# An attention and expert kernel: first-lot projections in fp32 from the loaded weights, two sets of second-stage moments, and bf16 bias sums

**Profiler page.** The page is one execution under the profiler, slowest core; times in us unless marked ns, Lnnn a source line. Parts: engine busy times, 40 slices in busy tenths (PEclk is TensorE's granted clock), DMA queues, the critical chain, the costliest instruction groups (busy, mean ns, idle before and its releaser), DMA issues.

```text
span 324.5 us, 14527 instructions
## 1 busy us (share of the span) xinstructions
PE 305.0 (94%) x5853; PEld 285.1 (88%) x5853; DVE 234.8 (72%) x818; ACT 197.8 (61%) x459; POOL 124.2 (38%) x181
## 2 busy tenths in 40 slices
PE   3999999999999999999999999999999999999960
PEld 2789899989999998999999999997899889999950
DVE  3866668777887876887787787879778457777650
ACT  3956756655665566657646665665649877766610
POOL 2717111313233132322313233134652636764543
PEclk9999999999999999999999999999999999999995
DMA  6999500100010010001001000000100100110000
GB/s 200 324 322 397 202 8 8 31 8 20 3 36 18 4 37 3 20 2 34 21 4 34 4 18 14 12 18 18 29 19 27 43 10 25 34 44 16 27 17 16
DMA packets 11696, 17.30 MB, mean 53 GB/s; under 512 B 1488, under 2 KB 7792, under 8 KB 11120
## 3 DMA queue, kind: packets, MB, share of 16 engines
q1 hardware_dynamic: 10096, 13.22, 12.8%
q0 software_dynamic: 1536, 3.17, 3.2%
HBM read 10.05 MB, written 6.33 MB: 50 GB/s over the span
## 4 chain that ended last, share of the span: by engine, by line
PE 89%; DVE 2%; issue 2%; POOL 2%; ACT 1%; DMA 1%; POOLq 0%; SPq 0%; DVEq 0%
PE ps_p L1255 30%; PE ps_p L1487 9%; PE ps_m L1404 9%; PE ps_o L1507 9%; PE ps_o L1321 6%; PE ps_o L1334 5%; PE ps_s L1298 5%; PE ps_t L1398 4%; PE ps_t L1310 4%; PE ps_t L1350 2%; PE ps_m L1350 2%; POOL rstd L546 1%; DMA w_full<-in_L_attn_w_qkv_dram 1%; PE ps_s L1249 1%; DVE expo L1187 1%
## 5 line engine op out<-in xcount | busy, mean ns | idle before, releaser
L450 POOL TENSOR_TENSOR og<-num,rden 128x512 f32<-128x512 f32 x32 | 33.6, 1049 | 126.5 <-DVE num L793 126.5
L579 ACT ACTIVATE expo<-ps_p 128x512 f32<-128x512 f32 x64 | 38.5, 601 | 52.1 <-PE ps_p L1255 52.1
L766 DVE SCALAR_TENSOR_TENSOR qk<-expo,relu 128x512 f32<-128x512 f32 x64 | 44.1, 706 | 16.1 <-ACT relu L580 15.8
L1255 PE MATMUL ps_p<-xt_hi,w_hi 128*128 128x256 f32 x128 | 40.2, 314 | 2.2 <-DVE w_lo L1030 2.2
L1487 PE MATMUL ps_p<-xt_all,w_now 128*128 (+1 forms) x312 | 41.1, 276 | 0.6 <-ACT xt_all L661 0.6
L580 ACT ACTIVATE relu<-ps_p 128x512 f32<-128x512 f32 x64 | 38.8, 606 | 0.0
L1487 PEld LDWEIGHTS ps_p<-xt_all,w_now 128*128 128x128 f32 x312 | 37.9, 192 | 0.8 <-ACT w_now L654 0.8
L1255 PE MATMUL ps_p<-xt_lo,w_hi 128*128 128x256 f32 x128 | 36.8, 287 | 0.0
L1255 PE MATMUL ps_p<-xt_hi,w_lo 128*128 128x256 f32 x128 | 36.7, 287 | 0.0
L585 ACT ACTIVATE v<-ps_p 128x512 f32<-128x512 f32 x32 | 19.2, 600 | 25.0 <-PE ps_p L1255 23.2
L1255 PE MATMUL ps_p<-w_hi,xt_hi 128*128 128x256 f32 (+1 forms) x96 | 33.5, 349 | 0.7 <-ACT relu L580 0.5
(11 more groups left out here) (210 smaller groups left out, 835.7 us busy)
## 6 DMA issues: line engine op xcount, KB each, us to landing
lots<-rows_all SPq DMA_DIRECT2D x4, 1032.0 KB, 10.6
w_tab<-in_L_ffn_W_dram SPq DMA_DIRECT2D x1, 2048.0 KB, 10.3
x_in<-in_L_attn_x_dram SPq DMA_DIRECT2D x8, 128.0 KB, 2.9
w_full<-in_L_attn_w_qkv_dram SPq DMA_DIRECT2D x8, 128.0 KB, 3.1
x_res<-in_L_attn_x_dram SPq DMA_DIRECT2D x16, 64.0 KB, 1.9
w_full<-in_L_attn_w_qkv_dram SPq DMA_DIRECT2D x2, 256.0 KB, 4.4
w_full<-in_L_attn_w_gate_dram SPq DMA_DIRECT2D x2, 256.0 KB, 4.7
wo<-in_L_attn_w_out_dram SPq DMA_DIRECT2D x1, 512.0 KB, 5.6
```

What stands on the lines that cost most here:

```text
L450: nc.gpsimd.tensor_tensor(og[:], num[:], rden[:].broadcast_to([P, 2 * LOT, HD]), ALU.mult).then_inc(og_ready, 1)
L579: nc.scalar.activation(expo[f % 2][:], ps_p[f % 2][:], ACT.Exp)
L766: nc.vector.scalar_tensor_tensor(qk[:, LOT * g + f, :, :, :].rearrange("p a b t -> p (a b t)"), expo[f % 2][:], 1.0, relu[f % 2][:], ALU.m ...
L1255: last = nc.tensor.matmul(dst, lhs, rhs, start=(i == 0), stop=(i == 2))
```

**Starting point.**

| What | Value |
|---|---|
| median of 3 runs | 325.5 us (325.39 to 326.35) |
| profiled execution | 326.48 us, span 324.5 us |
| TensorE (PE) busy | 305.0 us, 94% of the span |
| VectorE (DVE) busy | 234.8 us, 72% |
| ScalarE (ACT) busy | 197.8 us, 61% |
| GpSimd (POOL) busy | 124.2 us, 38% |
| PE share of the chain that ended last | 89% |
| PE busy in the first 6 us | 0.68 us |
| PE busy from 310.0 to 324.5 us | 3.25 us |

**Reference program.**

```python
# stage 1: causal linear attention with a gate
q, k, v = split(x @ w_qkv);  gate = sigmoid(x @ w_gate)
q = elu(q) + 1;  k = elu(k) + 1
kv = cumsum(k * v over time);  k_cum = cumsum(k over time)
out = (q . kv) / (q . k_cum + 1e-6) * gate
x = layernorm(x + out @ w_out)
# stage 2: every row goes to two neighbouring experts, chosen from its first two values
h = int(x[:, 0] + x[:, 1]) mod 8;  sel = (h, h + 1 mod 8)
for e in range(8):
    w = any(sel == e) / 2
    acc += w * (relu(x @ W1[e] + b1[e]) @ W2[e] + b2[e])
x = layernorm(x + acc)
```

**Modification.** The first lot is projected in plain fp32 from `w_full` and an unsplit copy of the turned input (`xt_whole`, which lies in `xt_all`), and the first lot's values go to the `ps_o` banks. Tiles 0 and 1 are still rounded by ScalarE; GpSimd rounds the six others, and VectorE subtracts tiles 2, 3, 5 and 7 ahead of the units and 0, 1, 4 and 6 in the first two units. Nine transposes of the identity are put before and behind the first transposes of the input. The biases are split into three bf16 parts, spread by tile in six steps of GpSimd between its divisions, and summed by three bf16 matmuls in place of one fp32 matmul. The second stage has two sets of `mv`, `veps` and `rstd`; tile 13 is finished one step later than before, and tile 14 after the moments of tile 15, whose scatters then come one after the other.

```diff
-        b2_by_tile = w_full[:, 0:4, :].rearrange("p a (b d) -> p (a b) d", d=D)
+        b2_by_tile = [sb_part.rearrange("p a (t d) -> p (a t) d", d=D)
+                      for sb_part in (w_full[:, 2 * i:2 * i + 2, :].bitcast(BF16) for i in range(3))]
+        b2_parts = [sb(f"b2_part{i}", [P, D], BF16) for i in range(3)]
-        expert_weight_t = sb("expert_weight_t", [P, P])
+        expert_weight_t = sb("expert_weight_t", [P, P], BF16)
...
-        W_ORDER = (0, 1, 4, 6, 2, 3, 5, 7)
+        ROUNDED = (2, 3, 5, 7, 4, 6)
...
-            for i in (4, 6, 5, 7):
-                pool.wait_ge(w_in[i], 16)
-                nc.gpsimd.tensor_copy(w_hi[:, i, :], w_full[:, i, :]).then_inc(w_hi_vg_ready, 1)
+            for i in ROUNDED:
+                pool.wait_ge(w_in[i], 32 if i < GROUPS else 16)
+                nc.gpsimd.tensor_copy(w_hi[:, i, :], w_full[:, i, :]).then_inc(w_hi_late_ready, 1)
...
                 divide(2 * m)
+                if m == 2:
+                    split_biases()
+                if 3 <= m < 9:
+                    spread_biases((m - 3) // 2, (m - 3) % 2)
...
             def deviation2(k):
+                i = k % 2
                 pool.wait_ge(mv2_ready, k + 1)
-                nc.gpsimd.tensor_tensor(veps[:], mv[:, 1:2], eps[:], ALU.add).then_inc(veps2_ready, 1)
+                nc.gpsimd.tensor_tensor(veps2[i][:], mv2[i][:, 1:2], eps[:], ALU.add).then_inc(veps2_ready, 1)
                 pool.wait_ge(veps2_ready, k + 1)
-                nc.gpsimd.tensor_tensor(rstd[:], veps[:], minus_half[:], ALU.pow).then_inc(rstd2_ready, 1)
+                nc.gpsimd.tensor_tensor(rstd2[i][:], veps2[i][:], minus_half[:], ALU.pow).then_inc(rstd2_ready, 1)
...
-            SCATTERED = (0, 0, 1, 1, 2, 3, 4, 6, 7, 8, 9, 10, 12, 13, 14, 15, 16)
+            SCATTERED = (0, 0, 1, 1, 2, 3, 4, 6, 7, 8, 9, 10, 12, 13, 14, 14, 16)
...
             for f in range(LOT):
                 exps(0, f)
-                if f % 2:
-                    weights(2 + f // 2)
             act.wait_ge(ones_set, 2)
             for b in range(B):
-                values(0, 0, b)
+                values(0, 0, b, ps_o[b])
+            keys(0)
             for b in range(B):
                 gates(0, 0, b)
-            keys(0)
...
+            dve.wait_ge(pe_xt, 1)
+            nc.vector.tensor_copy(xt_whole[:, :, 0:P], turned).then_inc(xt_first, 1)
+            nc.vector.tensor_copy(xt_whole[:, :, again], turned[:, :, 0:HD]).then_inc(xt_first, 1)
             split_hi(0)
             split_lo(0)
-            low_weights(0)
-            low_weights(1)
             rows(0, 0, 0)
             rows(0, 0, 1)
-            low_weights(4)
             rows(0, 0, 2)
-            low_weights(6)
+            low_weights(2)
             rows(0, 0, 3)
-            low_weights(2)
             low_weights(3)
             dve.wait_ge(causal_set, 1)
+            mask(0, 0)
             low_weights(5)
             low_weights(7)
-            mask(0, 0)
...
                     unit(r, g, b)
+                    if r == 0 and g == 0:
+                        low_weights((0, 4)[b])
+                        low_weights((1, 6)[b])
...
-                after(dve, y2_ready, t)
+                after(dve, y2_ready, t - 1)
...
-                if 0 < i <= PROMPT:
+                if 0 < i <= PROMPT or i == TILES - 2:
                     finish(i - 1)
                 if i < TILES:
                     moments(i)
...
-                if PROMPT <= i < TILES:
+                if PROMPT <= i < TILES - 3:
+                    finish(i)
+                if i == TILES - 1:
+                    finish(i - 1)
                     finish(i)
...
             def sum_biases(a):
                 part = HALVES[a // 2]
-                nc.tensor.matmul(bias_banks[a][:, 0:512], expert_weight_t[part, :],
-                                        b2_by_tile[part, 4 * a:4 * a + 4, :].rearrange("p t d -> p (t d)"),
-                                        start=True, stop=True).then_inc(bias_made, 1)
+                for i in range(3):
+                    last = nc.tensor.matmul(bias_banks[a][:, 0:512], expert_weight_t[part, :],
+                                            b2_by_tile[i][part, 4 * a:4 * a + 4, :].rearrange("p t d -> p (t d)"),
+                                            start=i == 0, stop=i == 2)
+                last.then_inc(bias_made, 1)
+
+            def project_first(f):
+                pe.wait_ge(w_in[f // 2], 32)
+                pe.wait_ge(xt_first, 1 if f < 2 else 2)
+                if f >= 2:
+                    pe.wait_ge(exp_done, f - 1)
+                for part in range(2):
+                    turned = HD if part and f >= 2 else 0
+                    cols = slice(256 * part + P * (f % 2), 256 * part + P * (f % 2) + P)
+                    last = nc.tensor.matmul(ps_p[f % 2][:, 256 * part:256 * part + 256].rearrange("p (b t) -> p b t", b=B),
+                                            w_full[:, f // 2, cols], xt_whole[:, :, turned:turned + P], start=True, stop=True)
+                last.then_inc(pe_qk, 1)
+
+            def warm(count):
+                for i in range(count):
+                    nc.tensor.transpose(ps_t[:, 0:P], ident[:], ident[:])
 
             pe.wait_ge(consts, 1)
+            warm(6)
             turn_x(0)
+            warm(3)
             for f in range(LOT):
-                pe.wait_ge(w_ready, f // 2 + 1)
-                project_qk(0, 0, 0, f)
-            pe.wait_ge(w_ready, 3)
-            for b in range(B):
-                project_v(0, 0, b)
-            pe.wait_ge(w_ready, 4)
-            for b in range(B):
-                project_gate(0, 0, b)
-            pe.wait_ge(wo_in, 16)
+                project_first(f)
+            pe.wait_ge(w_in[4], 16)
+            for b in range(B):
+                for swap in range(2):
+                    cols = slice(256 * swap, 256 * swap + 256)
+                    last = nc.tensor.matmul(ps_o[b][:, cols], xt_whole[:, b, HD * swap:HD * swap + P], w_full[:, 4, cols],
+                                            start=True, stop=True)
+                last.then_inc(pe_v, 1)
             turn_k(0, 0, 0, 0)
             scores(0, 0)
+            pe.wait_ge(w_in[6], 16)
+            for b in range(B):
+                pe.wait_ge(exp_done, 3 + b)
+                nc.tensor.matmul(ps_p[b][:, 0:512], xt_whole[:, b, 0:P], w_full[:, 6, :], start=True, stop=True).then_inc(pe_g, 1)
             pe.wait_ge(ktok_ready, 1)
-            pe.wait_ge(v_ready, 1)
+            pe.wait_ge(v_ready, 2)
             sum_kv(0, 0, 0, True).then_inc(pe_kv_first, 1)
```

More of the change, by code:

```diff
@@ L136, in build @@
         rstd = sb("rstd", [P, 1])
+        mv2 = [sb(f"mv2_{i}", [P, 2]) for i in range(2)]
+        veps2 = [sb(f"veps2_{i}", [P, 1]) for i in range(2)]
+        rstd2 = [sb(f"rstd2_{i}", [P, 1]) for i in range(2)]
         veps = sb("veps", [P, 1])
@@ L150, in build @@
         b2_rows = sb("b2_rows", [P, D])
-        b2_by_tile = w_full[:, 0:4, :].rearrange("p a (b d) -> p (a b) d", d=D)
+        b2_by_tile = [sb_part.rearrange("p a (t d) -> p (a t) d", d=D)
+                      for sb_part in (w_full[:, 2 * i:2 * i + 2, :].bitcast(BF16) for i in range(3))]
+        b2_left = sb("b2_left", [P, D])
+        b2_parts = [sb(f"b2_part{i}", [P, D], BF16) for i in range(3)]
         expert_weight = sb("expert_weight", [P, TILES, E])
-        expert_weight_t = sb("expert_weight_t", [P, P])
+        expert_weight_t = sb("expert_weight_t", [P, P], BF16)
         before = sb("before", [P, P], BF16)
@@ L233, in states @@
                     for i in range(B)]
+        xt_whole = xt_all[:, 0:3, :].rearrange("p t d -> p (t d)").rearrange("p (b d) -> p b d", b=B)
         state = [[sb(f"state{b}", [P, PAIRS, VW]) for b in range(B)], states(xt_all)]
@@ L266, in build @@
         filled = sem("filled")
-        w_hi_ready, w_hi_vg_ready = sem("w_hi_ready"), sem("w_hi_vg_ready")
+        w_hi_ready, w_hi_late_ready = sem("w_hi_ready"), sem("w_hi_late_ready")
         w_ready = sem("w_ready")
-        pe_xt, xt_half, xt_ready = sem("pe_xt"), sem("xt_half"), sem("xt_ready")
+        pe_xt, xt_half, xt_ready, xt_first = sem("pe_xt"), sem("xt_half"), sem("xt_ready"), sem("xt_first")
         pe_qk, exp_done, qk_ready = sem("pe_qk"), sem("exp_done"), sem("qk_ready")
@@ L292, in build @@
         hid_ready = [sem(f"hid_ready{i}") for i in range(2)]
-        b2_spread, weights_set, weights_turned, weights_t_ready, bias_made, based, rows_added, bias_added, added = (
-            sem("b2_spread"), sem("weights_set"), sem("weights_turned"), sem("weights_t_ready"), sem("bias_made"),
+        b2_split, b2_spread, weights_set, weights_turned, weights_t_ready, bias_made, based, rows_added, bias_added, added = (
+            sem("b2_split"), sem("b2_spread"), sem("weights_set"), sem("weights_turned"), sem("weights_t_ready"), sem("bias_made"),
             sem("based"), sem("rows_added"), sem("bias_added"), sem("added"))
```

(44 more changed lines are left out.)

**Estimate beforehand.** TensorE was taken as busy nearly all the time in attention and most of the expert stage, so savings at start, bias sums and tail reach the end: 1.5 + 0.7 + 1.2 = 3.4 us, giving 322.1 us, range 320.2 to 324.0.

**After the run.** Slower: a run takes 1.2% more time than it did.

| Kernel | Median | Runs | Ratio to before (95% interval) |
|---|---|---|---|
| before | 325.75 us | 325.39 to 326.35 | |
| after | 331.31 us | 328.11 to 331.37 | 1.0125 (1.0088 to 1.0163) |

The change makes the kernel slower, by about 1.25%. The profiled execution after took 331.31 us with a span of 329.5 us, 5.0 us more than before. The page of the kernel after: busy time, and the chain by engine.

A forecast was written before the change was run, and what follows sets the result against it.

The forecast's parts named there:

- 1.5 at the start: First lot: projecting from loaded weights at about 4.6 us starts the sum of keys and values at about 15 us; 1.5 us saved.
- 0.7 in the bias sums: Bias sums: three bf16 passes take about 0.7 us against 1.06 us for two side by side; two pairs save 0.7 us.
- 1.2 in the tail: Tail: two sets of moments let the add after tile 13 go 0.9 us earlier, last roots back to back; 1.2 us saved.
- mostly in its idle time: First units: four subtractions moved there cost VectorE 2.8 us, mostly while it is idle.
- GpSimd is idle in most of each unit, so I give it little: Attention units: the slower case of bias spreads between GpSimd's divisions got little weight; slower overall had chance 0.07.
- an f32 matmul of 256 columns at 0.45 us: First projections: one such matmul costs about 0.45 us, against some 0.36 us for the three passes it replaces.
- The strongest way to slower: Six bias spreads each delay a division 1 us, TensorE waits, paired sums separate (0.8 us each): 329.7 us; slower overall 0.07.

The follow-up runs named there:

- the first lot alone: The kernel before with only the new first lot, its fp32 bias sums and tail being the old ones; 328.38 us, ratio 1.0071.

**Why the prediction was wrong.**

The forecast was 322.1 us (320.2 to 324.0), a gain of 3.4 us made of 1.5 at the start, 0.7 in the bias sums and 1.2 in the tail. The measured time is 331.31 us.

**The main cause was no term of the sum at all.** The new first lot makes TensorE's instruction stream eleven instructions shorter ahead of the attention units. In the profiled execution of the changed kernel TensorE then stood still for 1.47 and 1.69 us in the middle of the attention stage, with nothing named that it waited for, and behind the second halt the granted clock fell to 0.50 for 3.4 us: together about 5.1 us by the start times of GpSimd's divisions, one in each unit. With eleven instructions put back in idle time, and nothing else touched, the changed kernel took 325.75 us instead of 331.31, and both halts were gone. The old kernel, made eleven instructions shorter with nothing of the change in it, took 0.9% longer than the old kernel beside it (seven of eight runs from 327.34 to 331.45 us, against 325.52 to 326.89), with the same halt. That the length of the stream brings the halts on is shown by these two runs. That a halt is the loading of code is a reading: the packets of the instruction queue ahead of each halt moved about 200 instructions later than in the executions without one, and this fits all profiled kernels. What makes them late stays open. The halts' price isn't fixed either: those seven runs spread over 4 us, and the changed kernel itself ran once in 328.11 us.

The Trainium skill, "Runtime: NRT & Kernel Launch", section "Instruction fetch mechanics", says that an engine's code is refilled in blocks of 256 instructions (16 KB) while the current one runs, at a cost that is mostly hidden. The packets of the profile, 16 KB each by 0.79 MB in 48, agree with the size of the block; if the reading above is right, four halts of 1.41 to 1.69 us show where the cost is not hidden.

**The moved work: "mostly in its idle time" for VectorE, and "GpSimd is idle in most of each unit, so I give it little".** This step of the prediction failed, and it is the second cause: the six passes by which GpSimd spreads the bias table, 2.0 us each between its divisions (one division a unit), had no term in the sum and little chance. The prediction looked for passes that hold up the divisions. They didn't: GpSimd was idle before each division. Instead VectorE's own instructions stood still while a pass ran: a normalisation of 0.34 us took 2.19 us beside a pass of 2.00 us. With the passes on the old first lot the stretch between the 7th and the 19th division took 86.19 us instead of 84.23, so 1.96 us. With the eleven instructions put back and the passes cut to a sixteenth of their width, the changed kernel went from 325.75 to 323.91 us. The Trainium skill, "SBUF — State Buffer", section "Who interferes with whom", states that VectorE and GpSimd share a pair of ports under an exclusive lock, which a VectorE instruction with two SBUF inputs, or in a two-port mode, needs; the trace agrees, with a normalisation or an absolute value held until the pass was over beside each of the six passes.

**Start, 1.5 us.** Mis-sized, it came out as 0.1 us at the seventh division, and nothing at the first sum of keys and values (16.50 against 16.45 us), which was forecast at about 15 us. The prediction priced an f32 matmul of 256 columns at 0.45 us by a row of the expert stage at a granted clock of 1.00. The first four took 0.95 us each, 3.80 us in all. The row of the old kernel's first projections showed this pace at the same place: twelve passes in 2.94 us are 0.74 us for three, where the prediction wrote 0.36. The trace's record of the granted clock begins at 8.38 us, when these four are done and the pace doubles; what comes ahead of it is counted as 1.00 by the profile, so the lower level is likely there and not recorded. With the first lot alone the record begins at 5.49 us, the first four matmuls took 2.52 us, the first sum of keys and values started at 15.29 us, and the kernel was 1.3 us ahead at the seventh division: the size forecast is nearly reached when TensorE reaches its pace early. Why it does so in one execution and not in another isn't shown. GpSimd's roundings of six weight tiles, which ran beside VectorE, drew a subtraction and the last step of the exponentials out to 1.02 us each instead of about 0.7. Behind the first sum, four late subtractions stood in the chain of the first units (1.20 us ahead of the first denominators), so that the first division came 1.1 us later than before; this loss was made up by the seventh.

**Bias sums, 0.7 us, and tail, 1.2 us.** Right. A pair of sums went from 1.06 to 0.76 us and the whole stage gave 0.65 us: from the 32nd division to the end of the last hidden matmuls the lag falls from 7.09 to 6.44 us. The tail gave 1.44 us: the lag falls from 6.44 to 5.0 us at the end of the span.

The balance of the profiled execution: -0.1 (start), +2.0 (passes) and +1.5 (first halt) by the 19th division, with 0.1 of rounding, +3.6 (second halt and slow clock), -0.65 and -1.44, which is +5.0 us within the rounding. Without the halts, with eleven instructions put back, the change is worth nothing clear of noise (325.75 against 326.12 us, ratio 0.9986, interval 0.9968 to 1.0004): what the sums and the tail give, the passes mostly take.

The strongest way to slower was named as GpSimd's six passes, with 329.7 us. That is near the measured time by luck: the passes were the smaller part, and they acted on VectorE and not on the divisions.

**What to carry to other kernels.**

When a kernel bound by TensorE has thousands of unrolled instructions, a change of a dozen of them at the start can move the time by more than 1% in a stage that it doesn't touch: look for "issue" waits of over a microsecond on TensorE, and try a padding in idle time before an idea is judged by its time. An idle engine is not free room: before work is put on GpSimd, look at what VectorE runs beside it, and keep each GpSimd instruction short or set it where VectorE is idle or reads from PSUM (a copy out of PSUM took 0.19 us beside a pass, as it did in the old kernel without one). A price taken from the middle of a kernel needn't hold at its start. Milestones that occur once in each unit, such as the divisions here, place a loss within microseconds.

**What the runs showed of the hardware.**

- TensorE can stand still with nothing named that it waits for: 1.41 to 1.69 us in four places of three kernels, each ending 2.3 to 2.6 us after the start of a packet of the instruction queue. All four stand in a row of 64 x 64 matmuls, in which 256 matmuls and weight loads run in about 2.4 us apart from the halt.
- Behind one such halt the granted clock fell to 0.50 for 3.4 us (+1.6 us for the kernel); behind the other three it stayed at 1.00.
- The granted clock's record begins between 5.1 and 9.7 us after the start of the span in the seven traces, and the pace of TensorE's matmuls doubles there: 256 columns of f32 start 0.85 us apart ahead of it and 0.43 us behind it in the changed kernel.
- The absolute value on 128 x 1 values takes 0.16 us alone and 1.93 us on VectorE beside a GpSimd pass of 2.0 us.
- Three bf16 matmuls of 512 columns on one half of the rows, run beside three on the other half, take 0.76 us, against 1.06 us for one f32 matmul on each half.
